# A transformer block on one core: the row-sum scaling and the LayerNorm affine step move from VectorE to ScalarE, and the static order of the work is changed

**Trace summary.** One profiled execution on the slowest core, in us unless ns is written; L12 is line 12 of the kernel. 1 busy time (PEld: TensorE's weight loads), 2 busy tenths in 40 slices (PEclk: granted clock), 3 DMA queues, 4 the chain that ended last, 5 costly groups with the idle time before them and its releaser, 6 DMA issues. The chain is left out here.

```text
span 1758.8 us, 38646 instructions
## 1 busy us (share of the span) xinstructions
PE 1482.4 (84%) x11874; PEld 1030.7 (59%) x11874; DVE 1526.8 (87%) x3162; ACT 1199.4 (68%) x3607; POOL 635.7 (36%) x551
## 2 busy tenths in 40 slices
PE   1658789989898988989898988989889898998875
PEld 1335556657575655657565665757566565756554
DVE  2587998999989999999999999899989999998651
ACT  1264767777686867768686776868677777878371
POOL 2405244343424433343434424342443334332401
PEclk9869999999999999999999999999999999999877
DMA  6273675656565565655666565656656565565441
GB/s 206 86 166 98 144 141 123 146 131 139 126 145 130 125 128 134 141 128 136 128 143 133 131 140 127 136 133 141 130 129 135 132 140 129 127 151 120 91 86 29
DMA packets 597154, 228.00 MB, mean 130 GB/s; under 512 B 545600, under 2 KB 562896, under 8 KB 596432
## 3 DMA queue, kind: packets, MB, share of 16 engines
q1 hardware_dynamic: 587792, 220.29, 56.6%
q10 hardware_dynamic: 9152, 5.13, 1.1%
HBM read 19.82 MB, written 4.19 MB: 14 GB/s over the span
## 5 line engine op out<-in xcount | busy, mean ns | idle before, releaser
L937 ACT ACTIVATE probs<-ps_scores,row_inv 128x256 f16<-128x256 f32 x1024 | 401.8, 476 | 313.5 <-DVE row_inv L809 310.9
L927 ACT ACTIVATE ps_scores<-ps_scores,neg_max 128x256 f32<-128x256 f32 x1024 | 458.4, 450 | 80.8 <-DVE neg_max L800 79.5
L817 DVE SCALAR_TENSOR_TENSOR probs<-ps_scores,row_inv,probs 128x256 f16<-128x256 f32 x1024 | 422.8, 475 | 30.1 <-ACT probs L937 26.8
L1193 PE MATMUL ps_scores<-k_T,q_T 64*128 64x256 f32 x2048 | 304.8, 417 | 167.9 <-DVE probs L817 154.0
L1193 PEld LDWEIGHTS ps_scores<-k_T,q_T 64*128 64x128 f32 x2048 | 186.2, 193 | 242.3 <-DVE probs L817 158.0
L800 DVE TENSOR_REDUCE neg_max<-ps_scores 128x4 f32<-128x1024 f32 x256 | 311.2, 1216 | 8.9 <-PE ps_scores L1193 8.9
L610 POOL TENSOR_TENSOR rstd<-var_eps,minus_half 128x2 f32<-128x2 f32 x64 | 47.6, 744 | 595.1 <-DVE var_eps L712 595.1
L1213 PE MATMUL ps_o<-turned_space,v 128*64 128x256 f16 x3072 | 232.2, 290 | 13.8 <-DMA turned_space<-probs 6.9
L1213 PEld LDWEIGHTS ps_o<-turned_space,v 128*64 128x64 f16 x3072 | 156.7, 114 | 108.0 <-issue 76.8
L927 ACT ACTIVATION_READ_ACCUMULATOR ps_scores<-ps_scores,neg_max 128x1 f32 x1024 | 212.9, 208 | 0.0
L625 POOL TENSOR_TENSOR q_T<-x_cos,swap 128x512 f32<-128x512 f32 x128 | 162.3, 1268 | 76.9 <-DMA swap<-x_sin 63.4
(11 more groups left out here) (122 smaller groups left out, 3194.0 us busy)
## 6 DMA issues: line engine op xcount, KB each, us to landing
swap<-x_sin SPq DMA_DIRECT2D x512, 128.0 KB, 2.1
x_in<-in_x SPq DMA_DIRECT2D x16, 256.0 KB, 2.8
turned_space<-probs SPq DMA_TRANSPOSE x256, 4.4
out<-x_res ACTq DMA_DIRECT2D x16, 256.0 KB, 3.1
c_in<-in_ctx SPq DMA_DIRECT2D x16, 192.0 KB, 2.7
v<-in_L_xcond_sa_wq SPq DMA_DIRECT2D x1, 1024.0 KB, 9.8
h_T<-in_L_xcond_sa_wkv SPq DMA_DIRECT2D x1, 1024.0 KB, 11.3
turned_space<-in_L_xcond_sa_wkv SPq DMA_DIRECT2D x1, 1024.0 KB, 13.4
```

Of the source, the lines that this page charges most:

```text
L817: last = nc.vector.scalar_tensor_tensor(out=probs_16[j][:, 1, a * N:(a + 1) * N], in0=ps_scores[j][:, a * N:(a + 1) * N], scalar=row_inv[: ...
L927: last = nc.scalar.activation(block, block, ACT.Exp, bias=neg_max[:, j, a:a + 1], accum_out=row_sum[:, j, a:a + 1])
L937: last = nc.scalar.activation(probs_16[j][:, 0, a * N:(a + 1) * N], ps_scores[j][:, a * N:(a + 1) * N], ACT.Copy, scale=row_inv[:, j, a:a ...
L1193: last = nc.tensor.matmul(ps_scores[g % 2][:, at:at + N], q[rows, s, tt * P:(tt + 1) * P], k[rows, s, :], start=True, stop=True)
```

**Old kernel.**

| what | value |
|---|---|
| median of 3 runs | 1759.25 us (1753.46 to 1764.6) |
| the profiled execution's own time | 1762.04 us |
| its span in the trace | 1758.8 us |
| mean granted TensorE clock | 0.961 |
| PE busy | 1482.4 us (84%) |
| DVE busy | 1526.8 us (87%), 3162 instructions |
| ACT busy | 1199.4 us (68%), 3607 instructions |
| POOL busy | 635.7 us (36%) |
| DMA | 228.00 MB, mean 130 GB/s |

**Task.**

```python
def _ln(x, w, b):
    mu = jnp.mean(x, -1, keepdims=True)
    var = jnp.mean((x - mu) ** 2, -1, keepdims=True)
    return (x - mu) * jax.lax.rsqrt(var + EPS) * w + b

def _adaln(x, c, lw, lb, gw, gb, bw, bb):
    g = (c @ gw + gb)[:, None, :]
    bt = (c @ bw + bb)[:, None, :]
    return _ln(x, lw, lb) * (1.0 + g) + bt

def _attn(xq, ctx, wq, wkv, wo, bo):
    q = _heads(xq @ wq)
    k, v = jnp.split(ctx @ wkv, 2, axis=-1)
    k = _heads(k); v = _heads(v)
    q = _rope(q, sq, cq); k = _rope(k, sk, ck)
    sim = jnp.einsum('bhnd,bhmd->bhnm', q, k) * DH ** (-0.5)
    a = jax.nn.softmax(sim, axis=-1)
    o = jnp.einsum('bhnm,bhmd->bhnd', a, v)
    return o.transpose(0, 2, 1, 3).reshape(...) @ wo + bo

attn_in = _adaln(x, cond, ln1_w, ...)
x = _attn(attn_in, attn_in, sa_wq, sa_wkv, sa_wo, sa_bo) + x
cross_in = _adaln(x, cond, ln1_w, ...)
x = _attn(cross_in, _ln(context, ca_lnc_w, ca_lnc_b), ca_wq, ...) + x
h = gelu(_adaln(x, cond, ln2_w, ...) @ ff_w1 + ff_b1)
x = h @ ff_w2 + ff_b2 + x
```

**Change tried.** The multiplication of the row sums by 1/1024 is issued by ACT behind the four exponentials of a pair, behind a wait for them, and DVE keeps only the reciprocal. The LayerNorm affine step is issued by ACT as two activations with a scale and a bias per partition; it has one more wait, for the low part of the LayerNorm before, which reads the same `y_T`. Twenty-odd moments of the schedule have other values, among them those of the reciprocal (1.02 to 0.98), the low part (1.31 to 1.23), the rope addition (3.43 to 2.02), the normalisation (0.6 to 1.02) and the bias addition (2.01 to 3.09).

```diff
-PAIR_TIME = {"step": 0, "max": 0.2, "exp": 0.64, "recip": 1.02, "probs high": 1.03, "probs low": 1.31, "turn": 1.5,
-             "pv": 3.08}
-QUAD_TIME = {"o high": 3.08, "o low": 3.45}
-
-UNIT_TIME = {"unit": 0.96, "parts": 1.1, "rope add": 3.43}
-NORM_TIME = {"stats": 0.5, "pow": 0.5, "norm": 0.6, "lnT": 2.49, "affine": 2.56, "bias": 2.01, "ln high": 3.48,
+PAIR_TIME = {"step": 0, "max": 0.21, "exp": 0.64, "recip": 0.98, "probs high": 1.03, "probs low": 1.23, "turn": 1.5,
+             "pv": 3.04}
+QUAD_TIME = {"o high": 3.08, "o low": 3.58}
+
+UNIT_TIME = {"unit": 0.9, "parts": 1.05, "rope add": 2.02}
+NORM_TIME = {"stats": 0.5, "pow": 0.5, "norm": 1.02, "lnT": 2.49, "affine": 2.56, "bias": 3.09, "ln high": 3.39,
              "ln low": 3.57}
-V_TIME = {"v high": 0.08, "v low": 0.4}
+V_TIME = {"v high": 0, "v low": 0.4}
...
-EVEN_TIME = {"wo": [1.5, 3.38], "ln": 0, "ff": 3.27, "v": [4.02, 4.37, 5.98, 6.98], "hidden": [7.43, 8.03, 8.14,
-             9.4], "out": [9.24, 10.73], "store": 11.02}
-ODD_TIME = {"wo": [3.78, 4.52], "ctx": 0.04, "ln": 4.3, "v": [5.06, 6, 6.8, 7.96]}
+EVEN_TIME = {"wo": [1.51, 3.23], "ln": 0.1, "ff": 3.03, "v": [3.99, 4.35, 5.76, 6.98], "hidden": [7.43, 8.02, 8.14,
+             9.5], "out": [9.24, 10.73], "store": 10.88}
+ODD_TIME = {"wo": [3.78, 4.39], "ctx": 0.09, "ln": 4.25, "v": [5.28, 5.79, 6.19, 7.03]}
...
-            def layernorm_affine(b, it, x):
...
-                dve.wait_ge(bank_filled, filled(b, w))
...
-                    last = nc.vector.tensor_scalar(y_T[0:rows, k, :], src[0:rows, k * N:(k + 1) * N], g, s,
-                                                   ALU.mult, ALU.add)
-                last.then_inc(y_T_made, 1)
...
             def row_inverse(b, g):
 
-                dve.wait_ge(probs_made, pair(b, g))
-                nc.vector.tensor_scalar(row_sum[:, g % NP, :], row_sum[:, g % NP, :], 1.0 / P_SCALE, None,
-                                        ALU.mult).then_inc(sum_scaled, 1)
                 dve.wait_ge(sum_scaled, pair(b, g))
                 nc.vector.reciprocal(row_inv[:, g % NP, :], row_sum[:, g % NP, :]).then_inc(inv_made, 1)
...
                         last = nc.scalar.activation(block, block, ACT.Exp,
                                                     bias=neg_max[:, j, a:a + 1], accum_out=row_sum[:, j, a:a + 1])
                 last.then_inc(probs_made, 1)
+                act.wait_ge(probs_made, pair(b, g))
+                nc.scalar.activation(row_sum[:, j, :], row_sum[:, j, :], ACT.Copy,
+                                     scale=1.0 / P_SCALE).then_inc(sum_scaled, 1)
...
+            def layernorm_affine(b, it, x):
+
+                kind, at = x
+                w = BANK_USES.index(("lnT", x))
+                src = bank_of(w)
+                act.wait_ge(bank_filled, filled(b, w))
+                n = NORMS.index(x)
+                act.wait_ge(*operand_ready(b - (0 if n else 1), NORMS[n - 1]))
+                act.sem_inc(act_passed, 1)
+                for k, (_, rows) in enumerate(widths(kind)):
...
+                    last = nc.scalar.activation(y_T[0:rows, k, :], src[0:rows, k * N:(k + 1) * N], ACT.Identity,
+                                                bias=s, scale=g)
+                last.then_inc(y_T_made, 1)
```

More of the change, by code:

```diff
@@ L339, in block_kernel @@
         gelu_made = sem("gelu_made")
-        sp_passed, dve_passed, pool_passed = sem("sp_passed"), sem("dve_passed"), sem("pool_passed")
+        sp_passed, dve_passed, pool_passed, act_passed = (
+            sem("sp_passed"), sem("dve_passed"), sem("pool_passed"), sem("act_passed"))
         CREDIT = 96
@@ L712, in layernorm_stats @@
                 nc.vector.tensor_scalar(var_eps[j][:], moments[j][:, :, 1], EPS, None, ALU.add).then_inc(var_made, 1)
-            def layernorm_affine(b, it, x):
-                kind, at = x
-                w = BANK_USES.index(("lnT", x))
-                src = bank_of(w)
-                dve.wait_ge(bank_filled, filled(b, w))
[L720 to L727, removed]
-                    last = nc.vector.tensor_scalar(y_T[0:rows, k, :], src[0:rows, k * N:(k + 1) * N], g, s,
-                                                   ALU.mult, ALU.add)
-                last.then_inc(y_T_made, 1)
             def context_low(b, x):
@@ L834, in body @@
                         elif kind == "recip" and what == "hole":
-                            stand_in(dve, sum_scaled, pair(b, g))
                             stand_in(dve, inv_made, pair(b, g))
@@ L866, in body @@
                                 split(i)
[L867 to L871, removed]
                     elif kind == "ln low" and x[0] == "ctx":
@@ L947, in v_high @@
                                      ACT.Copy, scale=1.0 / W_SCALE).then_inc(v_high_made, 1)
+            def layernorm_affine(b, it, x):
[7 more added lines that the diff above has]
+                for k, (_, rows) in enumerate(widths(kind)):
+                    if kind == "ctx":
+                        g, s = vec["ca_lnc_w"][0:rows, k:k + 1], vec["ca_lnc_b"][0:rows, k:k + 1]
+                    else:
+                        which = "2" if kind == "ff" else "1"
+                        slot = at if kind == "ff" else PASSES[at][1]
+                        g = gain[which][:, k, bass.ds(it * SLOTS + slot, 1)]
+                        s = shift[which][:, k, bass.ds(it * SLOTS + slot, 1)]
+                    last = nc.scalar.activation(y_T[0:rows, k, :], src[0:rows, k * N:(k + 1) * N], ACT.Identity,
+                                                bias=s, scale=g)
+                last.then_inc(y_T_made, 1)
             def layernorm_high(b, x):
@@ L996, in body @@
                             stand_in(act, probs_made, pair(b, g))
+                            stand_in(act, sum_scaled, pair(b, g))
                         elif kind == "probs high" and what == "run":
@@ L1020, in body @@
                             stand_in(act, v_high_made, v_no(ib, x))
+                    elif kind == "affine":
+                        if there:
+                            layernorm_affine(ib, it, x)
+                        else:
+                            stand_in(act, y_T_made, normed(ib, x))
                     elif kind == "ln high":
```

**Effect.** The edit saved 4.5% of the run time.

The changed kernel takes 1678.61 us (median of 4 runs, 1675.97 to 1687.38) against 1757.99 us of the kernel before on the same chip (4 runs, 1753.46 to 1764.6): ratio 0.9554, 95% interval 0.9507 to 0.9601, 79 us less. The profiled execution took 1677.9 us, its span is 1676.0 us.

A forecast was written before the change was run, and what follows sets the result against it. VectorE was taken to set the pace, with TensorE next. Of 160.7 us leaving VectorE, 0.3 us for each of 256 pairs was to come back: 1759 - 77 = 1682 us, range 1625 to 1748 us.

The forecast's parts named there:

- VectorE sets the pace: Middle of the run: VectorE is busy 1216.85 of 1300 us, 94%, against 74% for ScalarE.
- The mean of 381 ns for four elements holds more than work, and all of it leaves the queue: Row-sum scaling on VectorE: its 97.6 us of busy time exceed its work, and all of that goes from VectorE's queue.
- A little under half of the 160.7 us comes back: Scaling and affine step leaving VectorE, 0.63 us a pair: likeliest gain 0.3 us for each of 256 pairs, 77 us.
- ScalarE has room; it takes 114 us: ScalarE takes 53 us of scalings and 61 us of affine activations, having waited 310.9 us for inverted sums.
- On the chain from exponentials to reciprocal the scaling costs about what it did: Scaling on ScalarE: about the same cost on this chain, one engine hop replacing a second VectorE instruction.
- TensorE is the next limit: Middle of the run: TensorE is busy 1165.14 of 1300 us, 90%, a near limit with 135 us idle.
- The rival: Exponentials to scores: ScalarE's 114 us land in full, VectorE's relief returns 63 us, about 1810 us; slower by over 1%: 0.08.

**Why the prediction was right, and where it was not.**

The time came out as forecast, 1678.61 us against 1682 us, but half of the reason was missing from the forecast, and part of the hit is luck: the moves alone, in the old order of the work, brought 60.9 us (1759.8 to 1698.8 us) and not the 77 us forecast for them, and the new moments of the schedule, for which the forecast had no term, brought the rest.

The main cause of the gain is that the scaling of the row sums, 256 small instructions on VectorE, no longer stands still there while GpSimd works. In the kernel before, one took 161 ns on the median; 59 of the 256 took over 200 ns, up to 1257 ns, and every one of these began while a GpSimd instruction ran and ended 0.02 to 0.03 us after it. With the affine step already on ScalarE, putting the scaling into a form that did not wait once (a reduction over one element), still on VectorE, took the kernel from 1750.2 to 1689.1 us; moving it to ScalarE took it from 1750.2 to 1678.6 us. Of 71.6 us, 61.1 came with the form alone, and nearly all of them are the wait.

- "VectorE sets the pace": right. It was busy 94% of the middle, and where its load alone was changed, a microsecond of it moved the time by 0.86 us (256 small instructions added to the changed kernel) and 0.89 us (the scaling put into the form that did not wait). So VectorE's queue still sets the pace after the change.
- "The mean of 381 ns for four elements holds more than work, and all of it leaves the queue": right, and too briefly told. The forecast saw that there was an excess, 56.4 us by the trace, and did not ask what it was. It was the one thing worth knowing: with the cause named, a change that leaves ScalarE alone, another form of the same instruction, would have been seen (1689.1 us, with a scale of 1).
- "A little under half of the 160.7 us comes back": the sum was right (79 us, 0.49), its make-up was not. The half was chosen and not worked out. The forecast took a microsecond of either group as worth the same, which gives the scaling 47 us and the affine step 30 us of its 77. With the new moments the scaling alone brought 68.8 us and the affine step alone 19.1 us. This is the term that was mis-sized. One reason for the small gain of the affine step is in the rows: with the affine step gone and the scaling left, the scaling's own time rose from 90.2 to 108.3 us, so VectorE's busy time fell by 37.3 us only, and not by the 63 us of the affine step's rows. That the 55.8 us which ScalarE got in its place took back some of the rest fits the measured 0.51 us of time per microsecond, but was not isolated.
- "ScalarE has room; it takes 114 us": right. It took 118.2 us, and its wait for the inverted sums fell from 310.9 to 92.7 us.
- "On the chain from exponentials to reciprocal the scaling costs about what it did": wrong. On ScalarE every one takes 205 to 208 ns, against 381 ns on the mean before, and it no longer stands in VectorE's queue: by the starts and ends in the traces, a pair took 1.29 us on the mean from the end of its exponentials to the end of its reciprocal before, and 0.78 us after.
- The new moments had no term at all. Alone they cost 9.5 us (ratio 1.0062, 1.0045 to 1.0078); together with the moves they brought 20 us (1698.8 to 1678.6 us), though VectorE was busy 9.5 us more with them. What in them needs the moves stays open.
- "TensorE is the next limit": it went from 90% to 93% of the middle, and ScalarE from 74% to 83%. The rival, that ScalarE's additions land in front of exponentials that everything waits for, came in a small part: from the end of a pair's row maxima to its first exponential the traces show 0.53 us on the mean before and 0.62 us after (0.78 us with the moves in the old order). That is 0.08 us a pair against the 0.51 us won between exponentials and reciprocal, and TensorE's wait for the low part fell from 154.0 to 109.0 us.

The rule behind the wait is in the Trainium skill, page "SBUF — State Buffer", section "Who interferes with whom": a VectorE instruction in a two-port mode, or with two SBUF inputs against GpSimd's reads, and a GpSimd instruction block each other for a whole instruction, by the order of issue. The traces agree where VectorE came second and was held, in all 59 long scalings of the kernel before: one that began 0.09 us after a GpSimd instruction of 1.27 us ended 0.02 us after it. They do not agree that every GpSimd instruction holds VectorE to its end: 12 scalings of the same kernel began with 0.37 us of the context's normalisation left and 2 with 0.64 us of the reciprocal square root left, and they took 170 to 172 ns. Why these did not wait stays open; a GpSimd span in the trace is rough.

**What to carry to other kernels.**

When a small instruction has a mean far above its median, compare its longest ones with the other engines in the timeline before pricing it; the excess can have a cause that another form of the instruction, on the same engine, takes away. On an engine that was busy about nine tenths of the middle, 256 such instructions cost 58 us where they were added, and moving them away brought 72 us, at two different places of its queue. Price a move by what the busy time of the whole engine will do, not by the rows that leave: work that leaves can let what stays wait longer. The order of the work is a price of its own: it was worth 20 us here at nearly the same busy time.

**What the runs showed of the hardware.**

VectorE's `tensor_scalar` on fp32 in SBUF can wait for GpSimd even with four elements per partition: 156 to 1257 ns, the longest nearly as long as GpSimd's 1.27 us. It shows as busy time of the VectorE instruction and not as idle time. A `reciprocal` and a `tensor_reduce` on the same 128x4 tile did not: 177 to 180 ns in the kernel before, where 107 of 256 began beside GpSimd, and 141 to 159 ns. Products with one operand in PSUM did not either (679 to 694 ns for all 512 of them in the kernel before). A subtraction with both inputs in SBUF did. The two context subtractions of the changed kernel:

```profile
L722 DVE TENSOR_TENSOR ctx_T_low<-y_T,ctx_T_high x16: 415/419/1155, 132.2 to 1534.8; 128x256 f16<-128x256 f32 x16
L722 DVE TENSOR_TENSOR ctx_T_high<-y_T,ctx_T_high x16: 419/1390/1406, 133.4 to 1535.2; 64x256 f16<-64x256 f32 x16
```

The second took 418 to 420 ns in the kernel before and also with the moves in the old order. Only the new moments bring it behind a GpSimd instruction, in 13 of its 16 times: 12.7 us more of VectorE's busy time.
